# A recommender's forward pass: more waits that hold back the table gathers, and TensorE's program without its alignment

**Trace summary.** How to read it: one execution, slowest core, us unless ns; L and a number is a source line. 1 busy time by engine, 2 the same in 40 slices (tenths; PEclk the granted TensorE clock), 3 DMA queues, 4 the chain that set the end, 5 groups by cost and what they waited for, 6 DMA issues and landing times.

```text
span 542.7 us, 6057 instructions
## 1 busy us (share of the span) xinstructions
PE 440.8 (81%) x2262; PEld 235.1 (43%) x2262; DVE 151.5 (28%) x295; ACT 149.9 (28%) x334; POOL 393.8 (73%) x420
## 2 busy tenths in 40 slices
PE   0798889586896979979696997979779699988987
PEld 0134444252443535345253543535335254535676
DVE  1002334132140331413132141433213133332242
ACT  0331423131131421324141231323124141422422
POOL 5777777777777777777777777777777777777740
PEclk9999999799797988989798897999979799999999
DMA  8633323233332333323233332333324233332320
GB/s 269 136 60 26 28 27 27 27 27 26 26 28 26 27 27 26 28 26 28 26 28 26 27 28 26 27 27 27 26 26 28 26 27 27 27 27 27 27 22 2
DMA packets 17168, 19.41 MB, mean 36 GB/s; under 512 B 7359, under 2 KB 8386, under 8 KB 17127
## 3 DMA queue, kind: packets, MB, share of 16 engines
q0 software_dynamic: 13312, 13.66, 30.8%
q1 hardware_dynamic: 3408, 5.02, 2.8%
q10 hardware_dynamic: 420, 0.34, 0.3%
HBM read 18.99 MB, written 0.01 MB: 35 GB/s over the span
## 4 chain that ended last, share of the span: by engine, by line
POOL 59%; issue 22%; PE 14%; DMA 3%; DVE 1%; ACT 1%; ACTq 0%; POOLq 0%; DVEq 0%
POOL emb L249 59%; PE l_ps L684 4%; DMA emb<-table_dram,rows 2%; PE gram_ps L663 1%; PE gram_ps L604 1%; PE gram_ps L608 1%; DMA dw_sb<-dw_dram 1%; PE tr_ps L626 1%; PE l_ps L778 1%; PE gram_ps L778 1%; PE l_ps L690 1%; DVE gram_c L317 0%; PE l_ps L677 0%; PE l_ps L785 0%; DVE feat L284 0%
## 5 line engine op out<-in xcount | busy, mean ns | idle before, releaser
L249 POOL DMA_INDIRECT emb<-table_dram,rows x416 | 393.6, 946 | 130.2 <-issue 125.6
L684 PE MATMUL l_ps<-w_sb,feat 128*128 128x512 f32 x390 | 201.7, 667 | 3.6 <-DVE feat L284 1.2
L684 PEld LDWEIGHTS l_ps<-w_sb,feat 128*128 128x128 f32 x390 | 80.8, 217 | 105.7 <-issue 88.0
L626 PE MATMUL tr_ps<-ident_sb,emb 128*128 128x128 f32 x203 | 37.6, 303 | 54.7 <-DMA emb<-table_dram,rows 53.6
L317 DVE COPY gram_c<-gram_ps 32x432 f32<-32x432 f32 x60 | 36.6, 609 | 136.9 <-PE gram_ps L663 136.5
L458 ACT COPY gram_c<-gram_ps 32x432 f32<-32x432 f32 x60 | 30.6, 510 | 144.6 <-PE gram_ps L663 144.2
L663 PEld LDWEIGHTS gram_ps<-slots 64*128 64x128 f32 x960 | 56.1, 188 | 27.2 <-issue 15.2
L663 PE MATMUL gram_ps<-slots 64*128 64x108 f32 x960 | 61.2, 277 | 7.0 <-DVE gram_c L317 7.0
L284 DVE COPY feat<-tr_ps 128x512 f32<-128x512 f32 (+2 forms) x33 | 16.2, 490 | 177.3 <-PE tr_ps L626 174.5
L626 PEld LDWEIGHTS tr_ps<-ident_sb,emb 128*128 128x128 f32 x203 | 25.2, 151 | 81.2 <-issue 79.6
L446 ACT COPY slots<-tr_ps 64x256 f32<-64x256 f32 (+1 forms) x128 | 50.6, 395 | 1.1
(11 more groups left out here) (103 smaller groups left out, 197.6 us busy)
## 6 DMA issues: line engine op xcount, KB each, us to landing
emb<-table_dram,rows POOLq DMA_INDIRECT x416, 3.3
w_sb<-ow_dram SPq DMA_DIRECT2D x3, 1024.0 KB, 10.5
w1p_sb<-ow_pairs_dram SPq DMA_DIRECT2D x1, 708.0 KB
w_sb<-ow_dram SPq DMA_DIRECT2D x1, 512.0 KB, 22.2
w_sb<-ow_dram SPq DMA_DIRECT2D x1, 256.0 KB, 13.6
idx_raw<-idx_dram ACTq DMA_DIRECT2D x1, 208.0 KB, 2.7
w1d_sb<-ow_dram SPq DMA_DIRECT2D x1, 128.0 KB
w_sb<-ow_dram SPq DMA_DIRECT2D x1, 128.0 KB, 6.2
```

The costliest lines, as they stand in the source:

```text
L249: pool.indirect_dma_start(out=emb[:, t % RING, c // 2, c % 2 * D:(c % 2 + 1) * D], out_offset=None, in_=table, in_offset=bass.IndirectOffs ...
L626: last = nc.tensor.transpose(tr_ps[:, n % 2, (k - a) * P:(k - a + 1) * P], emb[:, t % RING, k, :], ident_sb[:])
L684: nc.tensor.matmul(l1_ps[t % 2][:], feat[t % 2][:, n - 1, :], w1_sb[:, n - 1, :], start=False, stop=False)
```

**Old kernel.**

| what | value |
|---|---|
| time, median of 3 runs | 544.71 us (544.57 to 544.85) |
| the profiled execution's own time | 544.56 us |
| its span | 542.7 us |
| PE busy | 440.8 us (81%) |
| POOL busy | 393.8 us (73%) |
| DVE busy | 151.5 us (28%) |
| ACT busy | 149.9 us (28%) |
| DMA engines, mean | 36 GB/s |
| chain that ended last | POOL 59%, issue 22%, PE 14%, DMA 3% |

**Reference program.**

```python
B, NF, D, V, NDENSE = (2048, 26, 64, 12500, 13)
h = jax.nn.relu(dense @ dw1 + db1)
dense_emb = jax.nn.relu(h @ dw2 + db2)
sparse_emb = emb_tables[f_ids, sparse_idx]              # 26 rows of 64 floats for each sample
emb = jnp.concatenate([dense_emb[:, None, :], sparse_emb], axis=1)
inter = jnp.einsum('bfd,bgd->bfg', emb, emb)
pairs = inter[:, iu0, iu1]                              # upper triangle, 351 products
z = jnp.concatenate([emb.reshape(emb.shape[0], -1), pairs], axis=1)
z = jax.nn.relu(z @ ow1 + ob1)                          # 2079 -> 512
z = jax.nn.relu(z @ ow2 + ob2)                          # 512 -> 256
z = jax.nn.relu(z @ ow3 + ob3)                          # 256 -> 128
return z @ ow4 + ob4
```

**Patch.** GpSimd gets new waits. From tile 1 on, each group's first gather waits for a group of transposes (before, this rule began at tile 3, and tiles 1 and 2 had one looser wait each). From tile 1 on, the groups 0, 1 and 2 also wait in their middle: for the third transposes of the tile before, for the first half of its gram, and for its first layer. TensorE's program loses the instruction that aligned it with fillers (`addr_align`). The weights of the dense part of the first layer are loaded ahead of the others, and TensorE waits for each part of the first layer's weights just before it uses it, no longer for all of them at once.

```diff
-        w1x_in = sem("w1x_in")
+        w1d_in = sem("w1d_in")
+        w1p_in = sem("w1p_in")
...
             sp.dma_start(ident_sb[:], ident).then_inc(ident_in, 16)
+            sp.dma_start(w1d_sb[:], ow1[0:D, :]).then_inc(w1d_in, 16)
             for n, (a, b) in enumerate(GROUPS):
                 sp.dma_start(w1_sb[:, a:b, :], w1_dram[:, a:b, :]).then_inc(w1_in[n], 16)
-            sp.dma_start(w1d_sb[:], ow1[0:D, :]).then_inc(w1x_in, 16)
-            sp.dma_start(w1p_sb[:], ow1_pairs.rearrange("(c r) n -> r c n", r=PR)).then_inc(w1x_in, 16)
+            sp.dma_start(w1p_sb[:], ow1_pairs.rearrange("(c r) n -> r c n", r=PR)).then_inc(w1p_in, 16)
...
             for t in range(TILES):
                 pool.wait_ge(rows_in, min(t, 1) + 1)
-                if 1 <= t < 3:
-                    pool.wait_ge(transposed, (t - 1) * NG + 1)
                 for n, (a, b) in enumerate(GROUPS):
-                    if t >= 3:
+                    if t >= 1:
                         pool.wait_ge(transposed, t * NG + (-2, 0, 1, 2)[n])
                     for c in range(2 * a, 2 * b):
+                        if t >= 1 and n < 3 and c == a + b:
+                            if n == 0:
+                                pool.wait_ge(transposed, (t - 1) * NG + 3)
+                            elif n == 1:
+                                pool.wait_ge(gram_done, 2 * (t - 1) + 1)
+                            else:
+                                pool.wait_ge(l1_done, t)
                         pool.indirect_dma_start(
...
         @block.tensor
         def _(pe):
-
-            pe.addr_align(256, offset=34)
             pe.wait_ge(dense_w_in, 4 * 16)
...
                         if t == 0:
-                            pe.wait_ge(w1x_in, 32)
-                            for w in w1_in:
-                                pe.wait_ge(w, 16)
+                            pe.wait_ge(w1d_in, 16)
...
+                        if t == 0 and n % 4 == 1:
+                            pe.wait_ge(w1_in[n // 4], 16)
                         nc.tensor.matmul(l1_ps[t % 2][:], feat[t % 2][:, n - 1, :], w1_sb[:, n - 1, :],
                                          start=False, stop=False)
 
             def pairs1(t):
+                if t == 0:
+                    pe.wait_ge(w1p_in, 16)
                 pe.wait_ge(pairs_in, t + 1)
```

**Estimate beforehand.** The prediction took GpSimd, issuing one gather every 1.25 us, to bound the kernel. It added 3.3 us of closed first-layer holds to 544.7 us, with start and tail adding nothing, for 548.0 us, range 544.8 to 552.8.

**Outcome.** Change in run time: +1.5%.

| kernel | time, median | against before |
|---|---|---|
| before | 544.7 us (544.57 to 546.26) | |
| changed | 552.58 us (551.73 to 554.28) | ratio 1.0147 (1.013 to 1.0164) |

The change makes the kernel slower by 7.9 us, 1.5%. The profiled execution took 551.95 us, its span is 550.1 us against 542.7 us.

The account below looks back on a forecast made before the run.

Parts of the forecast that it names:

- Where the work is held, and that a closed hold adds fully: GpSimd's gathers: first-layer hold closed in five tiles, by 0.1 to 1.3 us; closed waits add directly, open ones cost nothing.
- The early start: Program start: without fillers TensorE starts some 8 us sooner, tile 0's transposes end near 34 us, early holds stay open.
- The sum of the five holds: At the first-layer hold, the waits in tiles 5, 6, 9, 10 and 13 add up to 3.3 us.
- The tail: After the last gather: left as it is, adding nothing to the time.
- its case for a faster kernel: Without fillers TensorE is quicker per tile, every hold open, tail loses 1.5 us of code waits: 543.2 us; faster 0.14.

**Why the prediction missed the size.**

The forecast was 548.0 us, 3.3 us slower; measured were 552.58 us, 7.9 us slower. The direction and the mechanism of the holds were right; their size was not, and the end of the program was taken as unchanged, which it was not.

**The main cause.** GpSimd sets the pace with one gather every 1.25 us, and a gather that starts late is never made up. The new hold on the previous tile's first layer (`l1_done`, before the fifth gather of group 2) is released after the gather's turn in five of the tiles, 5, 6, 9, 10 and 13, by 6.76 us together in the profile. Added alone to the kernel before it cost 6.4 us (550.1 against 543.7 us); with it taken out of the changed kernel 1.35 us of loss were left (545.05 against 543.7 us); with it moved one gather later, 1.6 us (546.18 against 544.6 us). Most of the rest is a wait of 1.3 us in TensorE's last tile that no engine releases.

**Where the work is held, and that a closed hold adds fully: right.** The forecast named these five tiles and the rule that an open hold is free. The changed kernel without this one hold kept all the others, and from the second on no gather waited more than the usual 0.3 us.

**Why these five.** Ahead of each of the five, TensorE runs half of the second layer (four 512-column matmuls) between the two halves of the gram. Timeline of TensorE in the kernel before, ahead of tile 13's hold:

```profile
435.18 2.04 PE L663 MATMUL gram_ps<-slots 64*128 64x108 f32 x32
437.15 3.70 PE L715 MATMUL tr_ps<-h1t,w_sb 128*128 128x512 f32 x8
440.78 2.04 PE L663 MATMUL gram_ps<-slots 64*128 64x108 f32 x32
```

The first-layer sum then ends 16.8 us after the tile's last feature matmuls, against 14.7 to 15.6 us in the other ten tiles, in the kernel before and in the changed one alike. In these five the matmuls ended 0.10 to 1.25 us after the gather's turn by the trace before, less than this difference of 1.3 to 2.1 us. This is read from the traces; no run took the stage out.

**The early start: right.** The forecast put the 7.95 us gap before TensorE's first matmul down to the fillers and the code behind them, and expected the early holds to stay open without them. TensorE started at 9.56 instead of 17.40 us. With the alignment put back into the changed kernel the first gather of tile 1 came 6.3 us late and the kernel took 557.58 us. Whether the 7.95 us are the passing of 225 fillers or the loading of the block behind them is not separated; 33 fillers delayed nothing.

**The sum of the five holds: this step failed, 3.3 us against 6.76 us.** For each of the five tiles it compared the end of the matmuls of the pairs, the last ones of the first layer, with the time at which the gather would have started, and added up the differences (3.1 us if the gathers' starts are read one by one). Two things were missing, and a third is small.

- The restart. A gather behind a closed hold starts 0.27 to 0.28 us after that end. The timeline of TensorE in the changed kernel has the ends:

```profile
189.39 2.84 PE L696 MATMUL l_ps<-w1p_sb,pairs 118*128 118x512 f32 x6 [0.65 <-DVE pairs L304]
...
454.90 2.84 PE L696 MATMUL l_ps<-w1p_sb,pairs 118*128 118x512 f32 x6 [0.65 <-DVE pairs L304]
```

The gathers start at 192.51 and 458.01 us, 0.28 and 0.27 us later. Five times this is 1.4 us. It also turned the hold of tile 13, closed by 0.1 us in the forecast, into one of about 0.4 us.

- TensorE's clock. From the start of a tile's last gather to the end of the pairs' matmuls it took 26.71, 27.52, 26.57, 27.28 and 26.37 us before and 26.84, 27.20, 27.42, 27.43 and 27.57 us after: 2.0 us more in all, and 1.9 us of it lies in one stretch, the five first-layer matmuls that follow TensorE's wait for the gathers. Timeline before tile 13's hold, first of the kernel before, then of the changed one:

```profile
426.66 1.09 PE L626 MATMUL tr_ps<-ident_sb,emb 128*128 128x128 f32 x4 [3.41 <-DMA emb<-table_dram,rows]
429.19 0.45 PE L626 MATMUL tr_ps<-ident_sb,emb 128*128 128x128 f32 x1 [1.44 <-DMA emb<-table_dram,rows]
429.43 5.82 PE L684 MATMUL l_ps<-w_sb,feat 128*128 128x512 f32 x10
```

```profile
431.12 0.63 PE L630 MATMUL tr_ps<-ident_sb,emb 128*128 128x128 f32 x4 [4.00 <-DMA emb<-table_dram,rows]
433.65 0.44 PE L630 MATMUL tr_ps<-ident_sb,emb 128*128 128x128 f32 x1 [1.90 <-DMA emb<-table_dram,rows]
433.89 7.02 PE L688 MATMUL l_ps<-w_sb,feat 128*128 128x512 f32 x10
```

Busy time by engine and granted clock (the third figure from the end) of these stretches, first before, then after; the last row is the same work one tile later in the changed kernel:

```profile
429.50:435.30 5.80, 5.80 (x13) 2.29 (x14) 1.25 (x5) 0.39 (x1) 4.58 (x5) 0.77 0.26 25
```

```profile
433.90:440.90 7.00, 7.00 (x13) 2.67 (x12) 1.26 (x5) 0.00 (x0) 5.46 (x6) 0.63 0.28 26
467.90:472.40 4.50, 4.50 (x13) 1.83 (x14) 1.26 (x5) 0.77 (x2) 3.49 (x4) 1.00 0.26 25
```

The same five matmuls take 4.46 us at a granted clock of 1.00 (2.4 GHz), 5.82 us at 0.77 and 7.02 us at 0.63, that is with part of the stretch at 1.2 GHz. TensorE had stood idle for 4.00 and 1.90 us just before the slowest, and for 1.23 us before the fastest. The idle time alone does not order them: in the kernel before, 3.41 and 1.44 us went before 5.82 us, and ahead of tile 6's hold 1.79 and 1.89 us before 7.03 us. The forecast took the lengths of the one trace as if they were fixed. They are not: with the hold on the first layer taken out they alternated in four tiles in a row, 6.47, 7.32, 6.16, 7.24 us. By the rule above (lateness plus 0.28 us) that trace gives an estimate of 6.7 us for the five holds, where the trace before gives 4.5 us. What sets the share of the slow clock in each tile was not tested, and so 2 us of the 6.76 us are located but not explained further.

- The spacing. The gathers of the profiled execution were 0.0024 us closer, so each hold's turn, 21 gathers behind the last one of the tile before, came 0.05 us sooner. Five times this is 0.2 us. So 3.1 + 1.4 + 2.0 + 0.2 = 6.7 us.

**The tail: this step failed too.** The forecast took what follows the last gather as unchanged, and in its case for a faster kernel even as 1.5 us shorter without the fillers. It grew instead, from 19.42 to 20.94 us. The timeline of TensorE in the kernel before and then in the changed one shows where, after the last gram:

```profile
531.02 0.71 PE L778 MATMUL l_ps<-feat,w_sb 128*128 128x128 f32 x4
531.57 0.61 PE L778 MATMUL gram_ps<-feat,w_sb 128*128 128x128 f32 x4
```

```profile
536.91 0.38 PE L784 MATMUL l_ps<-feat,w_sb 128*128 128x128 f32 x1
538.60 0.60 PE L784 MATMUL l_ps<-feat,w_sb 128*128 128x128 f32 x3 [1.31 <-issue]
```

A matmul in the middle of an accumulation is held for 1.31 us with no releaser. Removing the alignment from the kernel before, and nothing else, cost 1.35 us, with a like wait of 1.05 us; another offset, which leaves 33 of the fillers, moved the wait 32 instructions earlier and cost 1.45 us. TensorE started early in all three (9.1 to 9.6 us), so the start does not place the wait; the number of instructions ahead of it does. The Trainium skill, "Advanced Engine Details and Errata", section ISA Cache, gives a cache line of 16 KB, 256 instructions; the trace before agrees, with 19 packets and 0.31 MB on one instruction queue, 16 KB each, and 18 packets once 225 fillers are gone. The Trainium skill, "Runtime: NRT & Kernel Launch", section Instruction fetch mechanics, calls the cost of crossing such a boundary mostly hidden. If the wait is such a crossing, 1.0 to 1.3 us of it were exposed here, in a tail of short matmuls. That it is the fetch of a block is the reading that fits the move by 32 instructions, but it is not shown: the traces name no releaser.

**What to carry to other kernels.**

Where one engine issues without a break, a wait put into its program is free or is paid in full. So for each such wait compare the release with its turn in the tightest tile, add the restart (0.3 us here), and take the slowest length that the producer's work has in any tile, not the one of that tile. With the 7.03 us that the five first-layer matmuls took before the worst hold in the trace before, this gives an estimate of 7.7 us for the five holds, above the 6.76 us that came. One gather, 1.25 us, more slack took the holds' loss from 6.76 to 0.64 us. And a change in the number of instructions can move a wait that sits at a place in the code: look in the critical tail for a wait of kind issue in the middle of a run of matmuls. One that stays at the same matmul is something else: a wait of 0.81 us of that kind, at the same group of second-layer matmuls near 488 to 503 us, is in every kernel here, with fillers and without.

**What the runs showed of the hardware.**

- A gather released by a semaphore of TensorE starts 0.27 to 0.28 us after the modelled end of the last matmul; one that waits for nothing has 0.30 us idle before it.
- Five float32 matmuls of 512 columns took from 4.46 to 7.33 us; at a granted clock of 1.00 they took 4.46 us, at 0.77 they took 5.82 us and at 0.63 they took 7.02 us.
- 225 filler instructions at the head of TensorE's program went with its first matmul at 17.40 us, 33 with 9.08 us and none with 9.42 us.
- A wait of 0.95 to 1.31 us that names no releaser stood in the last tile without the 225 fillers, and 33 fillers moved it 32 instructions earlier.
- The spacing of the gathers had two values in different executions, 1.2483 and 1.2507 us, and over 415 gathers this is 1.0 us of the kernel's time.
